# Causal attention inside a macaron block: whole-array masks, values of eight heads in one product, and narrow scores next to the weighted sum

**Profile.** One profiled execution on the slowest core, in us unless ns is written; L12 is line 12 of the kernel. 1 busy time (PEld: TensorE's weight loads), 2 busy tenths in 40 slices (PEclk: granted clock), 3 DMA queues, 4 the chain that ended last, 5 costly groups with the idle time before them and its releaser, 6 DMA issues.

```text
span 1596.1 us, 29240 instructions
## 1 busy us (share of the span) xinstructions
PE 1543.7 (97%) x8704; PEld 1041.6 (65%) x8704; DVE 1157.9 (73%) x2733; ACT 777.1 (49%) x1855; POOL 330.9 (21%) x780
## 2 busy tenths in 40 slices
PE   2999999999989999999999999999989999999998
PEld 2666666666666666666666666666656666666665
DVE  6977787777767676776767676776668777877775
ACT  3344333342466656666666656666643443333422
POOL 2000000000144444444444444444320000000000
PEclk9999999999999999999999999999999999999999
DMA  6443333333200000000000000000003333333332
GB/s 188 134 153 102 113 102 104 114 108 114 67 1 2 1 1 1 0 0 0 0 0 0 0 0 0 0 0 1 1 20 115 116 105 117 114 112 117 105 121 86
DMA packets 58801, 97.15 MB, mean 61 GB/s; under 512 B 6144, under 2 KB 15360, under 8 KB 58752
## 3 DMA queue, kind: packets, MB, share of 16 engines
q1 hardware_dynamic: 58752, 96.53, 18.9%
HBM read 92.83 MB, written 3.67 MB: 60 GB/s over the span
## 4 chain that ended last, share of the span: by engine, by line
PE 47%; issue 29%; POOL 19%; DVE 3%; DMA 1%; POOLq 1%; ACT 0%; SPq 0%; DVEq 0%
PE banks L376 17%; POOL work L1272 16%; PE banks L200 9%; PE banks L202 9%; PE banks L201 9%; POOL pool_pace L1267 3%; PE banks L338 1%; PE banks L348 1%; DVE work L1061 1%; DVE work L1033 1%; POOLq L1266 0%; DMA bias<-in_gate_bias 0%; DVE bn L871 0%; DMA work<-cw_rows 0%; PE banks L519 0%
## 5 line engine op out<-in xcount | busy, mean ns | idle before, releaser
L693 ACT ACTIVATE work<-banks 128x512 f32<-128x512 f32 x336 | 200.7, 598 | 463.5 <-PE banks L202 444.1
L1033 DVE TENSOR_TENSOR work<-banks,work 128x512 f32<-128x512 f32 x336 | 231.7, 690 | 155.5 <-ACT work L693 150.6
L376 PE MATMUL banks<-work,wd 128*128 128x512 f32 x672 | 342.9, 593 | 0.3 <-DVE work L1061 0.3
L750 ACT ACTIVATE work<-banks,nmax 128x512 f32<-128x512 f32 (+3 forms) x512 | 263.9, 530 | 31.2 <-DVE nmax L1115 31.2
L1272 POOL TENSOR_SCALAR work<-work,rrec 128x512 f32<-128x512 f32 (+3 forms) x512 | 270.6, 542 | 1.6
L200 PE MATMUL banks<-xT_hi,wg_hi 128*128 (+1 forms) x336 | 248.3, 739 | 0.0
L1061 DVE TENSOR_TENSOR work<-work 128x512 f32<-128x512 f32 x320 | 224.3, 701 | 15.1 <-DVE work L1033 9.5
L1115 DVE TENSOR_REDUCE nmax<-banks 128x2 f32<-128x1024 f32 (+3 forms) x256 | 204.2, 819 | 15.1 <-PE banks L479 13.8
L1133 DVE COPY stage<-banks 128x512 f32<-128x512 f32 x256 | 175.3, 685 | 47.6 <-PE banks L490 47.5
L490 PE MATMUL banks<-small,work 128*128 128x128 f32 x1280 | 199.8, 279 | 7.0 <-POOL work L1272 6.0
L490 PEld LDWEIGHTS banks<-small,work 128*128 128x128 f32 x1280 | 147.8, 141 | 44.3 <-issue 17.3
(11 more groups left out here) (116 smaller groups left out, 2230.2 us busy)
## 6 DMA issues: line engine op xcount, KB each, us to landing
work<-cw_rows SPq DMA_DIRECT2D x320, 256.0 KB, 3.1
x<-in_x SPq DMA_DIRECT2D x8, 256.0 KB, 7.9
out_rows<-x SPq DMA_DIRECT2D x8, 256.0 KB, 2.4
cw_rows<-cwT SPq DMA_DIRECT2D x16, 96.0 KB, 1.9
stage<-in_w_gate SPq DMA_DIRECT2D x3, 448.0 KB, 5.7
stage<-in_w_up SPq DMA_DIRECT2D x3, 448.0 KB, 6.5
wd<-in_w_down SPq DMA_DIRECT2D x3, 448.0 KB, 8.3
small<-in_small SPq DMA_DIRECT2D x1, 576.0 KB, 4.2
```

The source lines that it names most:

```text
L376: pe.matmul(psY, wd[:, j * P:(j + 1) * P], z[part_slot(j)], start=j == 0, stop=j == HT - 1, skip_group_check=True).then_inc(s["down_ps"], 1)
L693: nc.scalar.activation(silu[j % 2], psG[j % 3], ACT.Silu) \
L750: m = nc.scalar.activation(prob[:, p % 2, i, o:o + w], ps[:, i, so:so + w], ACT.Exp, bias=nmax[:, p % 2, i, qb:qb + 1], accum_out=rsum[:, ...
L1033: tt(gated[j % 3], psU[j % 3], silu[j % 2], ALU.mult) \
```

**Old kernel.**

| What | us |
|---|---|
| time, median of 3 runs | 1600.63 (1598.37 to 1601.08) |
| the profiled execution | 1598.28, its span 1596.1 |
| TensorE busy, whole span | 1543.7 (97%) |
| VectorE, ScalarE, GpSimd busy, whole span | 1157.9, 777.1, 330.9 |
| TensorE busy from 500 to 1100 us (attention) | 597.29 of 600, granted clock 1.00 |
| VectorE, ScalarE, GpSimd busy there | 421.47, 370.76, 254.64 |
| one slot (start of scores, 801.96, to the next, 813.32) | 11.36 |
| maxima of the narrow scores (VectorE, two, from 809.95) | 1.01 |
| exponentials of the narrow scores (ScalarE, four, from 811.15 to about 812.87) | 1.7 |
| copy of the fourth part of the transposes (ScalarE, 810.67) | 0.59 |

**Task.**

```python
x = x + 0.5 * ffn(layernorm(x))
n = layernorm(x)
q = (n @ Wq).reshape(B, S, 16, 64); k = ...Wk; v = ...Wv
scores = einsum('bqhd,bkhd->bhqk', q / 8, k) + causal_mask
out = einsum('bhqk,bkhd->bqhd', softmax(scores), v).reshape(B, S, 1024)
x = x + n + out @ Wo
x = x + 0.5 * ffn(layernorm(x))
```

**Change tried.** The masks of a score bank are now two matmuls (one for each head) on all 128 rows, ahead of the scores, where there were four on 64 rows each behind them; the scores add to them. The values product takes one 128-row tile of the chunk and 512 columns (eight heads) as a split product, with the weights split like those of q and k; a copy xT_whole goes. Values are computed three slots ahead. The narrow scores (u = 2) move from behind the third part of the transposes to behind the fourth, right before the weighted sum. ScalarE copies its part of the transposes behind the narrow exponentials. The normalised rows of the next chunk are prepared one slot earlier. The constants shrink.

```diff
-SMALL = 7 * P + E * TOPK + TB * G * G
+SMALL = 2 * P + E + TB * G * G
...
-    halves = [np.tile(m[i * DK:(i + 1) * DK], (2, 1)) for m in (ident, mask) for i in (0, 1)]
-    halves = halves[0:2] + [halves[2], halves[2], halves[3], halves[3]]
-    iota = np.broadcast_to(np.arange(E, dtype=np.float32)[None, :, None], (P, E, TOPK))
+    iota = np.broadcast_to(np.arange(E, dtype=np.float32)[None, :], (P, E))
...
-        NV = 4
-        values = work[:, 10 * CH:].rearrange("p (k t d) -> p k t d", k=NV, t=TB)
+        values = [work[:, 10 * CH:].rearrange("p (t d) -> p t d", t=TB),
+                  sb("values", [P, TB, CH])[:, :, :]]
...
-            def project_values(b, p):
-
-                for t in range(TB):
-                    m = pe.matmul(psC[:, t * P:(t + 1) * P], xT_whole[:, t * P:(t + 1) * P],
-                                  wv[:, p * P:(p + 1) * P], start=True, stop=True,
-                                  skip_group_check=True)
-                m.then_inc(s["v_ps"], 1)
-
-            def scores(b, p, u, first):
+            def project_values(parity, k):
+
+                t, i = k % TB, k // TB
+                rows = slice(parity * CH + t * P, parity * CH + (t + 1) * P)
+                mm3(pe, psC, [x[:, rows] for x in xT_parts],
+                    [w[:, 2, i * CH:(i + 1) * CH] for w in aw], True, True).then_inc(s["v_ps"], 1)
+
+            def masks(b, p, u, first):
+
+                n = pair(b, p)
+                if not (first and p == 0 and u < 2):
+                    pe.wait_ge(s["exp_done"], 4 * n + (-2, 0, 1)[u])
+                o, w = ((3 * P, P), (2 * P, P), (P, 2 * P))[u]
+                for i in (0, 1):
+                    pe.matmul(score_banks(p, u)[:, i, o:o + w], ident_bf, mask_bf[:, 0:w], start=True,
+                              stop=False, skip_group_check=True)
+
+            def scores(b, p, u):
...
-                                      qk[1][c][r, p % 2, 0:w], start=qb != 0 and k == 0, stop=False,
-                                      skip_group_check=True)
-
-                o, w = ((3 * P, P), (2 * P, P), (P, 2 * P))[u]
-                for k in (0, 1):
-                    for i in (0, 1):
-                        r = slice(i * DK, (i + 1) * DK)
-                        m = pe.matmul(ps[:, i, o:o + w], half[r, k * P:(k + 1) * P],
-                                      half[r, 2 * (k + 1) * P:2 * (k + 1) * P + w], start=False,
-                                      stop=k == 1, skip_group_check=True)
+                            m = pe.matmul(ps[:, i, o:o + w], qk[0][a][r, p % 2, qb * P:(qb + 1) * P],
+                                          qk[1][c][r, p % 2, 0:w], start=False, stop=k == 2,
+                                          skip_group_check=True)
...
                 wait_pT(0, n)
                 probT(b, p, 2)
-                if have_s:
-                    scores(*ahead(b, p, 1), 2, False)
-                if have_q:
+                if have_v:
                     wait_pT(1, n)
-                    project_values(b2, p2)
+                    if p == 5:
+                        pe.wait_ge(s["a_xT_lo"], b + 2)
+                    project_values((parity + (p >= 5)) % 2, (p + 3) % HP)
 
                 if have_q:
                     pe.wait_ge(s["k_lo"], n + 3)
                 else:
                     wait_pT(3, n - 1)
                 probT(b, p, 3)
-
-                if p == 5 and not last:
-                    pe.wait_ge(s["v_sb"], n + 3)
+                if have_s:
+                    masks(*ahead(b, p, 1), 2, False)
+                    scores(*ahead(b, p, 1), 2)
+
+                if p == 4 and not last:
+                    pe.wait_ge(s["v_sb"], n + 4)
                     a_prep(b + 1, psC)
...
-                nc.scalar.activation(xT_whole[:, :], ps, ACT.Copy)
...
-                if have_q:
-                    value_copy(*ahead(b, p, 2), first and p < 2)
-                for part in PT_ACT:
-                    pT_copy(b, p, part, first and p < 2)
-                if p == 5 and not last:
+                if not (last and p >= 5):
+                    value_copy(*ahead(b, p, 3), first and p < 5)
+                if p == 4 and not last:
                     a_xT_high(b + 1, psC)
...
                 if have_s:
                     exp(*ahead(b, p, 1), 2, False)
+                for part in PT_ACT:
+                    pT_copy(b, p, part, first and p < 2)
```

More of the change, by code:

```diff
@@ L61, in constants @@
     mask = np.where(np.arange(P)[None, :] > np.arange(P)[:, None], NEG, 0.0)
-    halves = [np.tile(m[i * DK:(i + 1) * DK], (2, 1)) for m in (ident, mask) for i in (0, 1)]
-    halves = halves[0:2] + [halves[2], halves[2], halves[3], halves[3]]
-    iota = np.broadcast_to(np.arange(E, dtype=np.float32)[None, :, None], (P, E, TOPK))
+    iota = np.broadcast_to(np.arange(E, dtype=np.float32)[None, :], (P, E))
     tie = np.broadcast_to((np.arange(G)[None, :] < np.arange(G)[:, None]), (P, TB, G, G))
-    small = np.concatenate([ident, *halves, iota.reshape(P, -1), tie.reshape(P, -1)], 1)
+    small = np.concatenate([ident, mask, iota, tie.reshape(P, -1)], 1)
     return small.astype(np.float32)
@@ L91, in build @@
         ident = small[:, 0:P]
-        iota = small[:, 7 * P:7 * P + E * TOPK].rearrange("p (e k) -> p e k", e=E)
-        tie = small[:, 7 * P + E * TOPK:].rearrange("p (t a b) -> p t a b", t=TB, a=G)
-        half = sb("half", [P, 6 * P], BF16)
+        iota = small[:, 2 * P:2 * P + E]
+        tie = small[:, 2 * P + E:].rearrange("p (t a b) -> p t a b", t=TB, a=G)
+        half = sb("half", [P, 3 * P], BF16)
+        ident_bf, mask_bf = half[:, 0:P], half[:, P:3 * P]
         gate_w = sb("gate_w", [P, E])
@@ L101, in build @@
         stage_flat = stage[:, :, :, :].rearrange("p a b c -> p (a b c)")
-        attn_w = stage_flat[:, 0:2 * H * DK].rearrange("p (w c) -> p w c", w=2)
+        attn_w = stage_flat[:, 0:3 * H * DK].rearrange("p (w c) -> p w c", w=3)
         pT = stage_flat[:, 0:4 * PW].rearrange("p (r c) -> p r c", r=2)
-        aw = [sb(f"aw_{n}", [P, 2, H * DK], F32R) for n in ("hi", "lo")]
+        aw = [sb(f"aw_{n}", [P, 3, H * DK], F32R) for n in ("hi", "lo")]
         wo = sb("wo", [P, H * DK])
-        wv = sb("wv", [P, H * DK])
         work = sb("work", [P, 14 * CH])
@@ L161, in build @@
         xT = sb("xT", [P, CH])
-        xT_whole = sb("xT_whole", [P, CH])
         nmax = sb("nmax", [P, 2, 2, TB])
@@ L322, in _ @@
                          wo_in.rearrange("(j p) d -> p j d", p=P)).then_inc(s["attn_w_loaded"], 16)
-            sp.dma_start(wv[:, :], wv_in).then_inc(s["attn_w_loaded"], 16)
+            sp.dma_start(attn_w[:, 2, :], wv_in).then_inc(s["attn_w_loaded"], 16)
             with sp.Fori(1, NC) as g:
@@ L425, in ffn @@
                     pe.wait_ge(s["a_xT_lo"], 1)
-                    pe.wait_ge(s["aw_lo"], 2)
+                    pe.wait_ge(s["aw_lo"], 3)
                     pe.wait_ge(s["gated_done"], tiles(NC - 1, HT - 1))
@@ L431, in ffn @@
                 if g0 == 0:
-                    scores(0, 0, 0, True)
-                    scores(0, 0, 1, True)
+                    masks(0, 0, 0, True)
+                    masks(0, 0, 1, True)
+                    scores(0, 0, 0)
+                    scores(0, 0, 1)
                 pe.wait_ge(s["x_added"], g0 + NC - 1)
@@ L462, in scores @@
                     pe.wait_ge(s["k_lo"], n + 1)
-                if not (first and p == 0 and u < 2):
-                    pe.wait_ge(s["exp_done"], 4 * n + (-2, 0, 1)[u])
                 ps = score_banks(p, u)
@@ L470, in scores @@
                             r = slice(i * DK, (i + 1) * DK)
-                            pe.matmul(ps[:, i, o:o + w], qk[0][a][r, p % 2, qb * P:(qb + 1) * P],
-                                      qk[1][c][r, p % 2, 0:w], start=qb != 0 and k == 0, stop=False,
-                                      skip_group_check=True)
-                o, w = ((3 * P, P), (2 * P, P), (P, 2 * P))[u]
-                for k in (0, 1):
-                    for i in (0, 1):
-                        r = slice(i * DK, (i + 1) * DK)
-                        m = pe.matmul(ps[:, i, o:o + w], half[r, k * P:(k + 1) * P],
-                                      half[r, 2 * (k + 1) * P:2 * (k + 1) * P + w], start=False,
-                                      stop=k == 1, skip_group_check=True)
+                            m = pe.matmul(ps[:, i, o:o + w], qk[0][a][r, p % 2, qb * P:(qb + 1) * P],
+                                          qk[1][c][r, p % 2, 0:w], start=False, stop=k == 2,
+                                          skip_group_check=True)
                 m.then_inc(s["s_ps"], 1)
@@ L501, in attend @@
                         wait_pT(ring[-1], n)
-                pe.wait_ge(s["v_sb"], n + 1)
+                pe.wait_ge(s["v_sb"], b * HP + (TB if p < TB else HP))
                 for kb in range(TB):
@@ L506, in attend @@
                         o = i * PW + KB_OFF[kb]
```

(55 more changed lines are left out.)

**Forecast.** TensorE was taken to bound attention, at 11.36 us a head pair. Savings of 0.09 to 0.20 us a pair, 6 to 13 us in all, and perhaps 2 us from constants and a copy led to 1590 us, range 1575 to 1603.

**Outcome.** Run time went up by 0.67%.

The changed kernel takes 1609.59 us (median of 4 runs, 1608.23 to 1611.47) beside 1599.5 for the kernel before: a ratio of 1.0067, 95% interval 1.0055 to 1.0079. It is slower by 10 us, where 1590 was forecast. The profiled execution took 1609.07 us, its span is 1606.1 us (1596.1 before).

The account below looks back on a forecast made before the run.

Parts of the forecast that it names:

- TensorE sets the pace: Attention stage: TensorE busy 597.29 of 600 us, so a cut from its stream counts 64 times unless a wait takes it back.
- The values product saves 0.29 us: Values product on TensorE: 0.99 us before, about 0.70 as three split parts 0.23 us apart, so 0.29 saved.
- The masks save little: Masks of a score bank: same columns in either form, so little saving expected; no separate size given.
- The fourth part of the transposes would wait for the low part of k: Transposes behind the values: they write the bank k was projected into and wait about 0.32 us for k_lo.
- The weighted sum would begin sooner: End of the transposes, masks and scores stretch: weighted sum at 810.33 against 810.42, 0.09 to 0.20 us a pair saved.
- a cover for the wait: Before the change, 1.04 us of narrow scores and values stand ahead of the transposed part that needs k_lo.
- The change of array form towards the weighted sum: Score blocks to weighted sum: if free, the new order saves one whole-to-split array change, up to 0.11 us a pair.
- the forecast's sum: Start of the weighted sum: 808.82 + 0.53 (transposes) + 0.22 (masks) + 0.76 (scores) = 810.33.
- The named way to slower: Narrow scores end 1.3 us later; maxima, exponentials and ScalarE copy may miss the next q projection; slower given 0.14.
- The price named for this way: If maxima, exponentials and ScalarE copy come 0.4 us late each pair, 6 us net are lost, at 1607 us.
- its net saving: Attention on TensorE: 0.09 to 0.20 us saved a pair, 6 to 13 us in all.
- The 2 us hoped for: Smaller constants load and one copy fewer per chunk at the a_xT hand-over: may give 2 us.

**Why the prediction was wrong.**

The forecast was 1590 us (1575 to 1603) for a measured 1609.59, slower by 0.67%. The main cause is the place of the narrow scores: behind the fourth part of the transposes they cost 0.30 us in a usual slot (four slots of eight in a chunk) and 13.5 us in all, of which some 8 us are in the slots and the rest at the loop's returns and at both ends of attention. With that move alone undone the kernel took 1596.07 us, 0.9978 of the time before. In a usual slot the move takes back what masks (0.07 us) and values (0.19) save; the rest of the loss is a longer TensorE loop, a ScalarE copy placed late, and a slower entry into attention.

- **TensorE sets the pace: right.** Slots changed by what its stream and its waits changed by.
- **The values product saves 0.29 us: oversized.** It takes 0.80 us where no wait covers it, not 0.70. A first part that follows another kind of step takes 0.33 to 0.34 us to the next, not 0.23. The q projection of the kernel before shows it already: its first part starts at 802.98, the next at 803.32. The saving is 0.99 - 0.80 = 0.19 us. In the changed kernel the wait for the low part of k hides this error.

```profile
802.98 0.50 PE L200 MATMUL banks<-xT_hi,aw_hi 128*128 x1
```

- **The masks save little: right in kind, small in size.** Alone they take the slot from 11.36 to 11.29 us and the kernel to 1596.7 us, 0.9977 of the time before.
- **The fourth part of the transposes would wait for the low part of k: right.** The forecast had them start 1.59 us after the part before (808.82 - 807.23); they start 1.57 after (803.33 - 801.76). TensorE keeps the order it is given. The Trainium skill, "TensorE: Matmul & The Clock Gate", The mechanism, says that matmuls are a strict FIFO, and the trace agrees: the masks and scores behind these transposes, which do not need it, wait too.
- **The weighted sum would begin sooner: this step failed.** Masks and narrow scores were summed as 0.22 + 0.76 = 0.98 us and took 1.22. 512 mask columns take 0.32 us (803.82 to 804.14), not 0.22. The scores take 0.90 us (804.14 to 805.04), not 0.76: the steps named, 0.23 and five of 0.11, already make 0.78, and leaving the score block takes 0.1 us more on its last step. The kernel before had shown the whole block, masks and scores, at 1.15 us (807.75 to 808.90); the forecast put the same block at 1.04 as a cover for the wait and at 0.98 as a cost. The change of array form towards the weighted sum, which the forecast hoped to be free and counted as up to 0.11 us saved, costs the same as the one towards the whole array: masks and scores take 1.22 us in both places. So the stretch is 3.28 us, for 3.10 in the forecast's sum (810.33 - 807.23), 3.19 before and 2.98 in the old order.
- **The named way to slower: half right.** In usual slots maxima, exponentials and ScalarE's copy end in time, the copy at 808.42 for a projection that starts at 808.95. They end late in two slots of a chunk (11.60 and 11.65 us for 11.41), where VectorE prepares the next chunk; with the copy alone put back the kernel took 1603.84 us for 1609.59, and with both moves undone 1589.41, 0.9931 of the time before. The price named for this way, 6 us, does not follow from the forecast's own numbers: 0.4 us in 64 slots is 25.6 us, and its net saving was 6 to 13. That the kernel with both moves undone lies beside the forecast of 1590 is chance, as it leaves out the two moves that the forecast counted in.
- **Not thought of: the loop.** The parity of the ring makes TensorE's loop two chunks long. That alone makes the kernel before 0.12% slower (1602.57 beside 1599.9 us), by 1.4 to 1.5 us at each of two returns. The changed kernel with a loop of one chunk is at 1.0036 for 1.0067. The Trainium skill, "Runtime: NRT & Kernel Launch", Instruction fetch mechanics, says that a taken branch whose target is outside the present window forces a DMA fetch before execution goes on. The traces fit this: with the longer loop alone, instruction packets on one queue go from 27 to 59, TensorE pauses at a return with no other engine to wait for, and the loop of one chunk returns with no pause.
- **Not thought of: the entry.** Prologue and first slots take 4.0 us more than before (42.78 for 38.74). Two things are seen there. TensorE waits 1.77 us for ScalarE's late copy (the row below), a wait that is gone with both moves undone. And from 440 to 455 us, around a pause of 3.65 us, the granted clock was 0.77 on average, for 0.89 in the kernel before, with a pause of 3.83: more of that time went at the 1.2 GHz level. With the narrow scores in the old place the way takes 40.28 us, with ScalarE's copy alone put back 41.05, with both 40.88; with the short loop it does not fall (43.78). The parts do not add up, and what is left was not isolated. The 2 us hoped for from smaller constants and one copy fewer were not isolated either.

```profile
459.14 0.50 PE L197 MATMUL banks<-xT_hi,aw_hi 128*128 128x512 f32 x1 [1.77 <-ACT stage L766]
```

**What to carry to other kernels.**

A filler step between a product and the step that waits for its low part is worth the wait that it covers (here 0.22 us): before moving it, work out when the slowest copy on that way ends and what then stands in front of the waiting step. On an engine that works in order, a step moved next to a like one gains only if the change of form between them is really saved; compare the last step of the block in both places. Ask of every unrolling what it does to the length of the loop's code, and of every copy moved behind other work whether it is still in time in the fullest slot, not in the usual one.

**What the runs showed of the hardware.**

Behind a short pause at the return to the top of the loop the clock can fall, and the slot then costs more than the pause. In the changed kernel TensorE stood still for 1.47 us at the second return, and the granted clock then fell to 0.50, the 1.2 GHz level. Its windows (stretch, length, busy us of each engine with instructions, granted clock, DMA share, GB/s):

```profile
913.00:915.00 2.00, 1.34 (x9) 0.84 (x10) 0.18 (x3) 0.09 (x1) 0.99 (x3) 0.98 0.03 8
915.00:917.00 2.00, 2.00 (x8) 1.54 (x8) 1.13 (x1) 0.53 (x2) 0.00 (x0) 0.50 0.00 0
917.00:919.00 2.00, 2.00 (x13) 1.45 (x12) 1.83 (x4) 1.41 (x5) 0.31 (x2) 0.66 0.00 0
```

The slot took 14.63 us; the first return, without that fall, 12.89. With ScalarE's copy put back ahead of the narrow exponentials, TensorE stood still for 1.33 us at the same place, the clock stayed at 1.00 from 911 to 917 us, and the slot took 12.91. The traces do not tell why it fell in the one and not in the other.

The masks of the narrow scores, two on the whole array, take about 0.1 us over their columns (0.32 us for 512, where 512 columns of a projection take 0.23), but the step behind the transposes starts 0.1 us sooner (0.43 us for 0.52). Priced by its own rows the new form looks dearer; alone in the kernel it gained 0.07 us a slot.
